# Row maxima moved into the shift row by a DMA within SBUF, in place of identity matmuls and a ScalarE copy

**Trace summary.** How to read it: one execution, slowest core, us unless ns; L and a number is a source line. 1 busy time by engine, 2 the same in 40 slices (tenths; PEclk the granted TensorE clock), 3 DMA queues, 4 the chain that set the end, 5 groups by cost and what they waited for, 6 DMA issues and landing times.

```text
span 656.1 us, 8861 instructions; the slowest of 8 cores (650.2 to 656.1 us)
## 1 busy us (share of the span) xinstructions
PE 611.0 (93%) x3244; PEld 517.7 (79%) x3244; DVE 445.3 (68%) x613; ACT 384.5 (59%) x597; POOL 143.4 (22%) x151
## 2 busy tenths in 40 slices
PE   1899999999999999999999999999899848899996
PEld 0688999888887787878788887878688647799985
DVE  3872323553358888888888878866758738886775
ACT  1342222223268989999898998898520217564861
POOL 4410000000030033213302220110734137424015
PEclk9898999999999999999999999999899877899999
DMA  8435999452369484486458447000620131020122
GB/s 228 140 103 169 277 284 259 144 177 107 118 170 246 69 186 121 76 178 159 91 125 186 124 71 160 17 16 19 211 66 1 28 104 37 27 72 26 56 80 97
DMA packets 73930, 79.13 MB, mean 121 GB/s; under 512 B 34412, under 2 KB 56700, under 8 KB 73760
## 3 DMA queue, kind: packets, MB, share of 16 engines
q1 hardware_dynamic: 72016, 73.14, 42.0%
q0 software_dynamic: 1872, 5.43, 3.0%
HBM read 52.26 MB, written 26.29 MB: 120 GB/s over the span
## 4 chain that ended last, share of the span: by engine, by line
PE 82%; DVE 8%; DMA 6%; issue 2%; ACT 2%; SPq 1%; POOLq 0%; POOL 0%; ACTq 0%
PE a_ps L539 15%; PE a_ps L542 8%; PE a_ps_m L189 7%; PE a_ps L229 7%; PE a_ps L654 7%; PE a_ps L230 7%; PE a_ps L655 7%; PE a_ps L656 7%; PE f_ps_i L1211 4%; PE f_ps_b L1192 3%; PE p_ps L992 3%; DMA f_late<-in_di 3%; PE f_ps_a L1174 2%; PE f_ps_f L1156 2%; DMA x<-in_same 2%
## 5 line engine op out<-in xcount | busy, mean ns | idle before, releaser
L218 DVE TENSOR_REDUCE a_mx<-a_ps_m 128x1 fp32r<-128x1024 f32 x96 | 117.4, 1223 | 35.9 <-PE a_ps_m L189 35.9
L257 DVE TENSOR_TENSOR a_pl<-x,xt 128x1024 fp32r<-128x1024 f32 x96 | 117.4, 1223 | 13.5 <-ACT xt L248 13.4
L240 ACT ACTIVATE x<-a_ps 128x1024 f32<-128x1024 f32 x96 | 97.9, 1020 | 19.6 <-PE a_ps L230 17.1
L248 ACT ACTIVATE xt<-x 128x1024 fp32r<-128x1024 f32 x96 | 101.7, 1060 | 2.8
L539 PE MATMUL a_ps<-vd,xt 128*128 128x512 f32 x288 | 92.1, 402 | 1.1 <-POOL rb L348 1.1
L229 PE MATMUL a_ps<-a_q,a_k 128*128 128x512 f32 x192 | 76.1, 396 | 0.0
L654 PE MATMUL a_ps<-xt,vd 128*128 128x512 f32 x192 | 75.8, 395 | 0.2 <-ACT x L276 0.2
L230 PE MATMUL a_ps<-a_q,a_k 128*128 128x512 f32 x192 | 75.7, 394 | 0.0
L655 PE MATMUL a_ps<-a_pl,vd 128*128 128x512 f32 x192 | 75.5, 393 | 0.0
L656 PE MATMUL a_ps<-xt,vd 128*128 128x512 f32 x192 | 75.4, 392 | 0.0
L539 PEld LDWEIGHTS a_ps<-vd,xt 128*128 128x128 f32 x288 | 55.8, 195 | 13.2 <-POOL rb L348 1.2
(11 more groups left out here) (168 smaller groups left out, 1094.6 us busy)
## 6 DMA issues: line engine op xcount, KB each, us to landing
qk_scr<-x SPq DMA_DIRECT2D x24, 512.0 KB, 2.8
a_q<-qk_scr SPq DMA_DIRECT2D x36, 256.0 KB, 6.4
a_k<-qk_scr SPq DMA_DIRECT2D x36, 256.0 KB, 7.3
wp<-in_L_conv_w_qkv SPq DMA_DIRECT2D x9, 768.0 KB, 7.2
v_scr<-x SPq DMA_DIRECT2D x24, 256.0 KB, 4.3
vd<-v_scr SPq DMA_DIRECT2D x12, 512.0 KB, 9.0
w_scr<-xt POOLq DMA_DIRECT2D x8, 509.2 KB, 6.9
o_raw<-in_x SPq DMA_DIRECT2D x6, 512.0 KB, 12.0
```

The costliest lines, as they stand in the source:

```text
L218: dve.reduce_max(att.mx[:, r, c:c + 1], att.ps_m[:, :], axis=AX.X).then_inc(att.max_read, 1)
L240: act.activation(att.prob[:, s % RP, :], att.ps_s[:, s % RS, :], ACT.Exp, scale=1 / math.sqrt(D)).then_inc(att.exp_done, 1)
L248: act.activation(att.ph[:, s % RP, :], att.prob[:, s % RP, :], ACT.Copy).then_inc(att.hi_done, 1)
L257: dve.tensor_tensor(att.pl[:, w, :], att.prob[:, w, :], f(att.ph[:, w, :]), ALU.subtract).then_inc(att.lo_done, 1)
```

**Starting point.**

- median of 3 runs: 655.59 us (653.75 to 657.55)
- the profiled execution: time, span of its slowest core: 657.94 us, 656.1 us
- spans of the cores: 650.2 to 656.1 us
- busy share of the span: PE, DVE, ACT, POOL: 93%, 68%, 59%, 22%
- 200 to 300 us: PE, DVE, ACT busy, granted TensorE clock: 100.00, 83.20, 90.28 us, 1.00
- 300 to 400 us: PE, DVE, ACT busy, granted TensorE clock: 100.00, 85.94, 90.46 us, 1.00
- weight load of a row-maximum matmul (L189), median: 188 ns
- ScalarE row copy (L209), 12 of them, median: 1018 ns
- DMA of `den_t` (4 KB as 128 x 32 bytes), issue to landing, median: 1.6 us

**Computes.**

```python
# x: (8, 768, 32, 32) f32, one image per core
t = gn(x).reshape(B, 768, 1024).transpose(0, 2, 1)        # 1024 tokens
q, k, v = split(t @ w_qkv + b_qkv)                        # 12 heads of 64
attn = softmax(q @ k.T * 64 ** -0.5, axis=-1)
x = x + to_image(concat_heads(attn @ v) @ w_proj + b_proj)
# then: group norm, rfft2, two complex block matmuls (8 blocks of 96) with a
# magnitude mask between them, irfft2, added to x
x = x + filter(gn(x))
```

**Modification.** The maxima are written negated by VectorE and brought into row 0 of `q2` by one DMA per head, from 128 partitions of 8 values to one partition of 1024. So that this order is the order of the queries, the row-maximum matmuls take the queries with stride 8: partition p, column c holds query 8p + c. The identity matmuls, the ScalarE copy and their semaphores go. `shift_load` for head 0 is issued in the QKV stage, for head 1 behind the loads of the projection weights and biases, for the others after the load of `den_t`.

```diff
@@ row_max_step(pe, att, s)
-        pe.wait_ge(att.shift_set, after(i, HB, r - 1))
...
-        mm = pe.matmul(att.ps_m[:, h], att.q1[:, r, c * P:(c + 1) * P], att.k1[:, r, h], start=True, stop=True)
+        mm = pe.matmul(att.ps_m[:, h], att.q1[:, r, c::NT], att.k1[:, r, h], start=True, stop=True)
...
-def turn_max_step(pe, att, identr, g):
+def shift_load(sp, att, g):
     i, r = divmod(g, HB)
-    pe.wait_ge(att.max_read, after(i, ST, r * NT + NT - 1))
-    for c in range(NT):
-        mm = pe.matmul(att.ps_m[0:1, c * P:(c + 1) * P], att.mx[:, r, c:c + 1], identr[:, :], start=True, stop=True)
-    mm.then_inc(att.turned, 1)
-def shift_step(act, att, g):
...
-    act.activation(att.q2[0:1, r, :], att.ps_m[0:1, :], ACT.Copy, scale=-1.0).then_inc(att.shift_set, 1)
+    sp.wait_ge(att.max_read, after(i, ST, r * NT + NT - 1))
+    sp.dma_start(f(att.q2[0:1, r, :].rearrange("o (p c) -> o p c", c=NT)), f(att.mx[:, r, :])).then_inc(att.shift_set[r], 16)
@@ take_max_step(dve, att, s)
-    if c == 0:
-        dve.wait_ge(att.turned, after(i, HB, r - HB))
-    dve.reduce_max(att.mx[:, r, c:c + 1], att.ps_m[:, :], axis=AX.X).then_inc(att.max_read, 1)
+    if c == 0 and i > 0:
+        dve.wait_ge(att.shift_set[r], 16 * i)
+    dve.tensor_reduce(att.mx[:, r, c:c + 1], att.ps_m[:, :], AX.X, ALU.max, negate=True).then_inc(att.max_read, 1)
@@ scores_step(pe, att, s)
-        pe.wait_ge(att.shift_set, after(i, HB, r))
+        pe.wait_ge(att.shift_set[r], 16 * (i + 1))
@@ qkv_stage, SyncE
+                if s == SHIFT_AT:
+                    sp.wait_ge(att.consts_set, 2)
+                    shift_load(sp, att, 0)
@@ attend_stage, SyncE
             sp.dma_start(wp[:, :, :], w_proj.rearrange("(t p) n -> p t n", p=P)).then_inc(att.wp_loaded, 16)
             for dst, src in ((att.bp, b_proj), (att.bv, b_v)):
                 sp.dma_start(dst[:, :], src.rearrange("(m p) -> p m", p=P), allow_slow_non_contiguous=True).then_inc(att.b_loaded, 16)
+            shift_load(sp, att, 1)
             for g in range(HEADS):
...
                     sp.dma_start(den_t[:, g % 2, :], den_scr[g].rearrange("(p c) -> p c", p=P)).then_inc(den_loaded, 16)
+                    if g + 2 < HEADS:
+                        shift_load(sp, att, g + 2)
                     sp.wait_ge(rec_done, g + 1)
@@ attend_stage, TensorE
-                if c == TURN and s // NT + 1 < HEADS:
-                    turn_max_step(pe, att, identr, s // NT + 1)
@@ attend_stage, ScalarE
-                if c == TURN + 1 and g + 1 < HEADS:
-                    shift_step(act, att, g + 1)
```

More of the change, by code:

```diff
@@ L281, in v_constants, with qkv_stage @@
     pool.memset(f(att.v[:, r, :, 3, :]), 0.0).then_inc(att.consts_set, 1)
-def qkv_stage(nc, block, sem, mem, x, w_qkv, b_qkv, same, ident, identr, same_in, ident_in, att, qk_scr, v_scr):
+def qkv_stage(nc, block, sem, mem, x, w_qkv, b_qkv, same, ident, same_in, ident_in, att, qk_scr, v_scr):
     CW = 2 * P
@@ L299, in qkv_stage @@
     LEAD_AT = [ITEMS - LEAD - 4 + s + (3 if s >= NT else 0) for s in range(LEAD)]
-    TURN_AT = LEAD_AT[NT - 1] + 2
+    SHIFT_AT = LEAD_AT[NT - 1] + 1
     WARM = 8
@@ L413, in _ @@
         def _(act):
-            for q, n in ((att.shift_set, HB), (att.exp_done, ST), (att.hi_done, ST)):
+            for q, n in ((att.exp_done, ST), (att.hi_done, ST)):
                 act.sem_inc(q, n)
@@ L434, in _ @@
             split_weights(1)
-            act.wait_ge(const_loaded, 16)
-            act.activation(identr[:, :], ident[:, :], ACT.Copy).then_inc(att.consts_set, 1)
             act.wait_ge(bias_loaded, 16)
@@ L451, in _ @@
                     act.activation(dst, ps[:, s % BANKS, 0:CW].rearrange("p (g e) -> p g e", g=VH), ACT.Copy).then_inc(hi_done, 1)
-                if s == TURN_AT:
-                    shift_step(act, att, 0)
                 if s + 1 in SCORES_AT:
@@ L528, in _ @@
         def _(pe):
-            for q, n in ((att.max_mm, ST), (att.turned, HB), (att.scores_done, ST)):
+            for q, n in ((att.max_mm, ST), (att.scores_done, ST)):
                 pe.sem_inc(q, n)
@@ L566, in _ @@
                         mm.then_inc(mm_done, 1)
+            pe.wait_ge(const_loaded, 16)
             for s in range(2 * FIRST, ITEMS):
@@ L577, in _ @@
                     row_max_step(pe, att, LEAD_AT.index(s))
-                if s == TURN_AT:
-                    pe.wait_ge(att.consts_set, 3)
-                    turn_max_step(pe, att, identr, 0)
                 for t in range(CT):
@@ L583, in _, with attend_stage @@
                 mm.then_inc(mm_done, 1)
-def attend_stage(nc, block, sem, mem, identr, att, w_proj, b_proj, b_v, w1, w2, b2, qk_scr, v_scr, den_scr, den_t, rec_t, rec_scr, rb_loaded, den_loaded, w_scr):
+def attend_stage(nc, block, sem, mem, att, w_proj, b_proj, b_v, w1, w2, b2, qk_scr, v_scr, den_scr, den_t, rec_t, rec_scr, rb_loaded, den_loaded, w_scr):
     TURN = 3
@@ L596, in attend_stage @@
         qk_loaded, consts_set = att.qk_loaded, att.consts_set
-        max_mm, max_read, turned, shift_set = att.max_mm, att.max_read, att.turned, att.shift_set
+        max_mm, max_read, shift_set = att.max_mm, att.max_read, att.shift_set
         o_raw, rb, wp = mem.o_raw, mem.rb, mem.wp
@@ L644, in weighted @@
                     if i == 0 and c == 0:
-                        pe.wait_ge(consts_set, 5 + 2 * r)
+                        pe.wait_ge(consts_set, 4 + 2 * r)
                     if s == 0:
@@ L1440, in build @@
         sem = lambda n: ctx.enter_context(nc.semaphore(n))
-        ident, identr, same = sb("ident", [P, P]), sb("identr", [P, P], F32R), sb("same", [P, len(SAME_PAIRS), P], F32R)
+        ident, same = sb("ident", [P, P]), sb("same", [P, len(SAME_PAIRS), P], F32R)
         den_t, rec_t = sb("den_t", [P, 2, NT]), sb("rec_t", [P, 2, NT])
@@ L1455, in build @@
         att.consts_set, att.wp_loaded, att.b_loaded = sem("a_consts_set"), sem("a_wp_loaded"), sem("b_loaded")
-        att.max_mm, att.max_read, att.turned, att.shift_set = sem("a_max_mm"), sem("a_max_read"), sem("a_turned"), sem("a_shift_set")
+        att.max_mm, att.max_read, att.shift_set = sem("a_max_mm"), sem("a_max_read"), [sem(f"a_shift_set{r}") for r in range(HB)]
         att.on_done, att.rec_done, att.rec_stored = sem("on_done"), sem("rec_done"), sem("rec_stored")
@@ L1501, in build @@
                     att.ps_o = att.ps[:, 4:6, :].rearrange("p h n -> p (h n)")
-                    qkv_stage(nc, block, sem, mem, xv, w_qkv, b_qkv, same, ident, identr, same_in, ident_in, att, qk_scr, v_scr)
-                    attend_stage(nc, block, sem, mem, identr, att, w_proj, b_proj, b_qkv[2 * C:3 * C], w1, w2, b2, qk_scr, v_scr, den_scr, den_t, rec_t, rec_scr,
+                    qkv_stage(nc, block, sem, mem, xv, w_qkv, b_qkv, same, ident, same_in, ident_in, att, qk_scr, v_scr)
+                    attend_stage(nc, block, sem, mem, att, w_proj, b_proj, b_qkv[2 * C:3 * C], w1, w2, b2, qk_scr, v_scr, den_scr, den_t, rec_t, rec_scr,
                                  rb_loaded, den_loaded, w_scr)
```

**Effect.** Run time went up by 1.2%.

| | before | after |
|---|---|---|
| median | 654.96 us (4 runs, 653.75 to 657.55) | 664.08 us (4 runs, lowest 661.24) |
| ratio, 95% interval | | 1.0119 [1.0066, 1.0172] |
| the profiled execution: time, span of its slowest core | 657.94, 656.1 us | 661.24, 659.5 us |
| first to last weighted-sum matmul, median of 8 cores | 264.0 us (263.6 to 264.7) | 269.05 us (268.3 to 270.1) |

The change made the kernel slower by 1.2%: 7.8 us by the ratio, 4 to 11 us by its interval. The last row of the table is a ruler for the part that the change touches. It is read on each core from the first and last start of the matmuls of one line of the weighted sums (L654 before, L641 after); it varies far less from core to core than the whole span, and it grew by 5 us. The rest of the 7.8 us lies within the interval.

The account below looks back on a forecast made before the run. TensorE was taken to bound the attention stage. From 655.6 us, less 7 for the identity matmuls, plus 8 for head 1's wait and 1 for a lower clock, came 657.6 us; forecast 657, range 649 to 670.

Parts of the forecast that it names:

- no clear change: Whole kernel: the sum of 657.6 us against 655.6 read as the same time, chance 0.41; faster 0.24, slower 0.35.
- TensorE bounds the stage: Attention stage: TensorE busy without a gap at full clock, so ScalarE's 12 row copies of 1.02 us give nothing.
- The identity matmuls: Attention stage, before the scores matmuls: removing them saves about 0.6 us a head, 7 us over twelve heads.
- No wait in the steady heads: Steady heads: the row's DMA has about 2.8 us, den_t lands in 1.6 us, so no wait expected.
- One wait of about 8 us in head 1: Head 1's scores: row behind 2.3 MB of projection weights lands at 211.3 to 212.6; TensorE waits about 8 us.
- The lower clock behind it: TensorE after head 1's wait: it may resume at a lower clock, for which 1 us was added.
- The stride: Row-maximum matmuls: left open; if weight loads rise from 188 to 282 ns, some 50 ns show on 192 matmuls, 10 us.

**Why the prediction had the wait right and came out low.**

The main cause of the measured outcome is one wait. The 4 KB row of head 1's maxima was issued behind 2.3 MB of projection weights and two small bias loads; it took 9.0 to 10.8 us to land, and TensorE stood for 6.1 to 7.9 us (7.0 in the mean of the cores) and then lost 1.5 us more at a granted clock of 0.50, some 8.5 us in all. With that one DMA issued ahead of the weights and nothing else altered, the kernel took 653.29 us, 0.9969 [0.9942, 0.9997] of the kernel before, where the change as made stood at 1.0119 [1.0066, 1.0172]; the stretch of the weighted sums fell from 269.05 to 260.5 us.

The forecast was 657 us, 2 us over the kernel before, with a range of 649 to 670 and "no clear change" as the likeliest case. The range held 664.08 us. The likeliest case held by a bound of 2%, as the whole interval of 1.0119 [1.0066, 1.0172] is inside it; yet the interval leaves out 1, so the kernel is slower, by four times what was forecast. Step by step:

- TensorE bounds the stage, so only its time counts: right. ScalarE's 12 row copies of 1.02 us went too, and with the strided queries and the wait taken out a head was shorter by 0.62 us, which the gap of the identity matmuls accounts for alone.
- The identity matmuls cost 0.6 us a head, 7 us in all: right. With contiguous queries in place of the strided ones, and the weights loaded late, a head took 22.20 us against 22.82 before, 0.62 us less. Eleven of the twelve lie in the stretch of the weighted sums, 6.8 us.
- No wait in the steady heads: right. The row landed in 1.9 us (forecast, from the load of the sums in the same shape: 1.6), within the 2.8 us that one step leaves. In the changed kernel no core's waits outside head 1 came to 1 us.
- One wait of about 8 us in head 1, because its row stands behind the weights: right in place and cause, slightly long. It was 6.1 to 7.9 us. On the slowest core the row landed at 209.7 where 211.3 to 212.6 was forecast, but its stretch of weighted sums also began 3 us earlier than on the core that the forecast was read from, and the wait was 7.9 us.
- The lower clock behind it, 1 us, a guess that no row gave: low. On the slowest core the seven distances between starts behind the wait took 3.15 us in place of 7 x 0.23 = 1.6 us, so 1.5 us. That a wait 1 us long and a clock 0.5 us low nearly cancel is luck.
- The stride, left out of the sum and named as open: this is the step that failed. The prediction knew that a slower weight load would show on TensorE, took 188 ns to 282 ns as the bad case and priced it at 10 us, but added nothing for it. The load went further, to 322 ns, and far less of it showed: 0.31 us a head, some 3.3 us in the stretch of the weighted sums, where the same reasoning, (322 - 230) ns on 192 matmuls, gives 18 us. A step with two strided loads took 2.79 to 2.80 us in place of 2.77, and the step behind a head's change 2.90.

With the terms as measured the sum over the stretch is -6.8 + 7.0 + 1.5 + 3.3 = 5.0 us, and the stretch of the weighted sums grew by 5.0 us. The forecast sum rose by 2 us and the measured time by 7.8 us; 3.3 of the 5.8 us between them are the term that was left at zero. The whole time rose by 7.8 us (4 to 11), and what lies between 5 and 7.8 was not resolved: the slowest of eight cores adds its own variation.

Why 134 ns more per load cost so little can only be argued. Before, a load of 188 ns fitted under the 230 ns of a matmul; 322 ns doesn't, yet two of them in a row cost 20 to 30 ns together. The Trainium skill, in "TensorE: Matmul & The Clock Gate", section "Architectural detail: the array is 16× 32×32, not 1× 128×128", says that TensorE pulls weight loads ahead of matmuls in flight and that a matmul can begin before its weight load has completed. The small cost beside the long load agrees with that; no run here took it apart.

The strongest rival to the one wait was a cost in every head. It falls by the traces: the steady heads were 0.33 us shorter than before, but for one head on one core (core 7, 23.1 us). It falls again by the contiguous queries, which brought the weight load back to 188 ns and left a wait of 7.0 to 8.8 us. A second rival is that the two bias loads held the row rather than the weights. No run moved the weights alone; by the packets of the changed kernel the engines moved pieces of over 2 KB alone from 198 to 204 us, and most small pieces moved from 206 to 208 us, so the weights had the larger part of the 10.8 us and the biases, by that reading, some 2 us near its end.

**What to carry to other kernels.**

A small DMA that an engine waits for had the latency of what was in flight ahead of it, 9.0 to 10.8 us in place of 1.9: look for what its queue, and every other queue on the same DMA engines, was given in the 10 us before, and issue it first. Judge a change that moves a hand-over to a DMA separately for the first rounds and for the steady ones, since the steady gain here (0.33 us a head) was real and one wait of 8.5 us at the start undid it twice over. A cost that is known to be possible goes into the sum with its chance, not beside it.

**What the runs showed of the hardware.**

- A weight load of 128 f32 columns took 188 ns with contiguous columns and 322 ns with columns 32 bytes apart. The Trainium skill gives a cause in "SBUF — State Buffer", section "Door 1: The DMA port swizzle": lines of 16 bytes, and a penalty for each access that goes to a new line. The trace agrees in that 32 bytes apart was slower; no other stride was run.
- That 134 ns cost TensorE only 0.3 us per 16 such matmuls, in steps of twelve matmuls of which two had the slow load.
- A DMA of 4 KB within SBUF landed in 9.0 to 10.8 us on SyncE's queue behind 2.3 MB and two bias loads, in 7.1 to 8.7 us on ScalarE's queue with those in flight on SyncE's, and in 1.9 us (3.2 and 3.8 on two cores) when issued just ahead of them. Its issue held SyncE for 6.52 us behind them and for 0.52 us ahead of them, on core 6.
- After 7.9 us of idleness the matmuls started 0.43 us apart for about 3 us, at a granted clock of 0.50, the level of 1.2 GHz; after 1.0 us of idleness they started 0.23 us apart from the second one on, at a granted clock of 1.00, the level of 2.4 GHz.
